# Chunk matmuls of a linear-attention layer reordered, with the k-feature by v sums in 128x32 tiles

## The diff under test

The sums of k features and v (`add_state`) are made in four 128x32 tiles of the array instead of two 128x64 ones, with twice the matmuls; they go into the MLP's two PSUM banks with semaphores of their own. Where a sequence runs beside an MLP, TensorE's order per chunk is now: half a tile of the MLP, the transposes, the projection of the chunk before, probs with v for both halves, the sums, the state with q features for both halves, and the scores of the next chunk for both halves. VectorE's order in these passes becomes residual, sums, state, first mask half, divide, second mask half. The pass without an MLP keeps its old order.

```diff
@@ -56,24 +56,33 @@
 
 
 def use_score(c, half, odd):
-    return [(24, 26), (30, 33), (37, 40), (45, 48)][c][half] + odd
+    return (24, 30, 37, 44)[c] + 2 * half + odd
 
 
 def use_kf(c, half):
-    return (28, 35, 43)[c] + half
-
-
-def use_sum(c):
-    return (32, 39, 47)[c]
+    return (28, 34, 41)[c] + half
 
 
 def use_proj(c):
-    return (42, 50, 51, 52)[c]
-
-
-BANK = [n % RING for n in range(52)] + [3]
+    return (36, 43, 48, 49)[c]
+
+
+BANK = [n % RING for n in range(24)] + [0, 1, 2, 3, 0, 1,
+                                        2, 3, 0, 1, 2, 3, 0,
+                                        1, 2, 3, 0, 1, 2, 3,
+                                        0, 1, 2, 3, 0, 3]
 TURNS = [BANK.count(b) for b in range(RING)]
 NTH = [BANK[:n].count(BANK[n]) for n in range(len(BANK))]
+
+FIRST_ORDER = list(range(30)) + [30, 31, 32, 33, 34, 35, 37, 38, 39, 40, 36, 41, 42, 44, 45, 46, 47, 43, 48, 49]
+FIRST_NTH = [[BANK[m] for m in FIRST_ORDER[:FIRST_ORDER.index(n)]].count(BANK[n]) for n in range(len(BANK))]
+
+
+def nth(n, seq):
+    return FIRST_NTH[n] if isinstance(seq, int) and seq == 0 else NTH[n]
+
+
+SUM_BANK = (1, 1, 0)
 F_RING = 2
 F_XT, F_L1, F_L2 = 0, 6, 6 + HT
 
@@ -491,11 +502,10 @@
                             act.activation(kf[:, c % 2, 4 * half:4 * half + 4, :].rearrange("p g f -> p (g f)"),
                                            ring[BANK[n]][:, :], ACT.Copy).then_inc(ring_drained[BANK[n]], 1)
                         if c == 0:
-                            n = use_sum(0)
-                            filled(act, n, a)
+                            act.wait_ge(sum_filled, a * (TT - 1) + 1)
                             act.activation(state[:, :, :].rearrange("p g c -> p (g c)"),
-                                           ring[BANK[n]][:, 0:PAIRS * 2 * HD], ACT.Copy
-                                           ).then_inc(ring_drained[BANK[n]], 1)
+                                           fring[SUM_BANK[0]][:, 0:PAIRS * 2 * HD], ACT.Copy
+                                           ).then_inc(sum_drained, 1)
                     if a is not None:
                         guess_inverse(c, a)
                     if f is not None and c in (0, 2):
@@ -703,11 +713,10 @@
                 nc.vector.stream_shuffle(den[:, :], den_ba[:, 1, :], SWAP).then_inc(den_ready, 1)
 
             def grow_state(c, a):
-                n, before = use_sum(c), use_sum(c - 1)
-                filled(dve, n, a)
-                dve.wait_ge(ring_drained[BANK[before]], a * TURNS[BANK[before]] + NTH[before] + 1)
+                dve.wait_ge(sum_filled, a * (TT - 1) + c + 1)
+                dve.wait_ge(sum_drained, a * (TT - 1) + c)
                 flat = state[:, :, :].rearrange("p g c -> p (g c)")
-                tt(flat, ring[BANK[n]][:, 0:PAIRS * 2 * HD], flat, ALU.add).then_inc(ring_drained[BANK[n]], 1)
+                tt(flat, fring[SUM_BANK[c]][:, 0:PAIRS * 2 * HD], flat, ALU.add).then_inc(sum_drained, 1)
 
             def divide(c, a, steps):
                 dve.wait_ge(inv_guessed, a * TT + c + 1)
@@ -819,7 +828,7 @@
                     for half in range(2):
                         mask(0, half, a)
                 for c in range(TT):
-                    if a is not None:
+                    if f is None:
                         if c < TT - 1:
                             mask(c + 1, 0, a)
                         take_sums(c, a, steps)
@@ -827,10 +836,21 @@
                             if c:
                                 grow_state(c, a)
                             mask(c + 1, 1, a)
+                        divide(c, a, steps)
+                        if c:
+                            residual(c - 1, a, steps)
+                    elif a is not None:
+                        if c:
+                            residual(c - 1, a, steps)
+                        take_sums(c, a, steps)
+                        if 0 < c < TT - 1:
+                            grow_state(c, a)
+                        if c < TT - 1:
+                            mask(c + 1, 0, a)
                         if c < TT - 1 or not beside:
                             divide(c, a, steps)
-                        if c:
-                            residual(c - 1, a, steps)
+                        if c < TT - 1:
+                            mask(c + 1, 1, a)
                     if f is not None and c in (0, 2):
                         hidden(6 + c // 2, f)
                 last = a is not None and not more
@@ -1005,7 +1025,7 @@
                                    ident[:, :])
                     ins.then_inc(ring_filled[BANK[n]], 1)
 
-            def causal_sum(c, half, a):
+            def within(c, half, a):
 
 
                 if half == 0:
@@ -1021,28 +1041,34 @@
                     heads = slice(2 * HD * odd, 2 * HD * (odd + 1))
                     for j in range(4):
                         ins = mm(o_ps[odd][32 * j:32 * j + 32, half, :], v[:, c, 4 * half + j, heads],
-                                 probs[:, 2 * half + odd, j, :], start=True, stop=(c == 0))
-                if c:
-                    for j in range(4):
-                        p = 4 * half + j
-                        for odd in range(2):
-                            part = slice(FD * odd, FD * (odd + 1))
-                            ins = mm(o_ps[odd][32 * j:32 * j + 32, half, :], state[part, p, :],
-                                     feat[part, p, 0, c * P:(c + 1) * P], start=False, stop=True)
+                                 probs[:, 2 * half + odd, j, :], start=(half == 0), stop=(c == 0 and half == 1))
+                if c == 0 and half:
+                    ins.then_inc(o_filled, 1)
+
+            def before(c, half, a):
+
+                for j in range(4):
+                    p = 4 * half + j
+                    for odd in range(2):
+                        part = slice(FD * odd, FD * (odd + 1))
+                        ins = mm(o_ps[odd][32 * j:32 * j + 32, half, :], state[part, p, :],
+                                 feat[part, p, 0, c * P:(c + 1) * P], start=False, stop=(half == 1))
                 if half:
                     ins.then_inc(o_filled, 1)
 
-            def add_state(c, a):
+            def add_state(c, f, a):
                 for half in range(2):
                     taken(use_kf(c, half), a)
-                n = use_sum(c)
-                bank_free(n, a)
+                if c and SUM_BANK[c] == SUM_BANK[c - 1]:
+                    pe.wait_ge(sum_drained, a * (TT - 1) + c)
+                elif f is not None:
+                    f_taken(F_L1 + (5, None, 6)[c], f)
                 for p in range(PAIRS):
-                    for hl in range(2):
-                        part = slice(FD * hl, FD * (hl + 1))
-                        ins = mm(ring[BANK[n]][part, 2 * HD * p:2 * HD * (p + 1)], kf[:, c % 2, p, part],
+                    for part in range(4):
+                        hl, rows = part // 2, slice(32 * part, 32 * part + 32)
+                        ins = mm(fring[SUM_BANK[c]][rows, 2 * HD * p:2 * HD * (p + 1)], kf[:, c % 2, p, rows],
                                  v[:, c, p, 2 * HD * hl:2 * HD * (hl + 1)], start=True, stop=True)
-                ins.then_inc(ring_filled[BANK[n]], 1)
+                ins.then_inc(sum_filled, 1)
 
             def project_out(c, a):
                 n = use_proj(c)
@@ -1054,6 +1080,41 @@
                 ins.then_inc(ring_filled[BANK[n]], 1)
 
             halves = (range(HT // 2), range(HT // 2, HT))
+
+            def chunks_alone(a):
+                for c in range(TT):
+                    if c < TT - 1:
+                        turn_kf(c, a)
+                    for half in range(2):
+                        within(c, half, a)
+                        if c:
+                            before(c, half, a)
+                        if c < TT - 1:
+                            if half:
+                                add_state(c, None, a)
+                            scores(c + 1, half, a)
+                    if c:
+                        project_out(c - 1, a)
+
+            def chunks_beside(f, a):
+                for c in range(TT):
+                    if c == 2:
+                        pe.wait_ge(sum_drained, a * (TT - 1) + 2)
+                    hidden1(6 + c // 2, f, halves[c % 2])
+                    if c < TT - 1:
+                        turn_kf(c, a)
+                    if c:
+                        project_out(c - 1, a)
+                    for half in range(2):
+                        within(c, half, a)
+                    if c < TT - 1:
+                        add_state(c, f, a)
+                    if c:
+                        for half in range(2):
+                            before(c, half, a)
+                    if c < TT - 1:
+                        for half in range(2):
+                            scores(c + 1, half, a)
 
             def sequence(f, a, following):
                 if a is not None:
@@ -1081,23 +1142,13 @@
```

(38 more changed lines are left out.)

## What the kernel has to compute

```python
def step(carry, inp):                     # one chunk of 128 tokens
    kv_state, k_state = carry
    q_ch, k_ch, v_ch = inp
    kv_prod = jnp.einsum('bhtf,bhtd->bhtfd', k_ch, v_ch)
    kv_cur = jnp.cumsum(kv_prod, axis=2) + kv_state[:, :, None]
    k_cur = jnp.cumsum(k_ch, axis=2) + k_state[:, :, None]
    ctx = jnp.einsum('bhtf,bhtfd->bhtd', q_ch, kv_cur)
    den = jnp.maximum(jnp.einsum('bhtf,bhtf->bht', q_ch, k_cur), 1e-06)
    out_ch = ctx / den[..., None]
    return ((kv_cur[:, :, -1], k_cur[:, :, -1]), out_ch)
...
x = layernorm(x + attn(x))
x = layernorm(x + ffn(x))
```

## Where the time went without the edit

| what | value |
|---|---|
| time, median of 3 runs | 1401.86 us (1401.74 to 1401.91) |
| profiled execution, its own time and its span | 1402.52 us, 1400.8 us |
| busy share: TensorE, VectorE, ScalarE | 97%, 77%, 38% |
| TensorE's share of the chain that ended last | 94% |
| the chunk stage of one middle sequence, chain of waits | 715.03 to 746.63 us, no wait in it |
| two blocks of probs with v and two of state with q in a chunk, chain of waits | 0.57 and 0.38 us each |
| one mask operation of VectorE (L688) | 683 ns mean; two of them from 724.89 to 726.09 us |
| a divide (L714, L716, L719) | 726.09 to 727.34 us |
| adding to the state (L710) | 732.37 us, the next operation at 732.70 us |
| L994, L1023, L1030, L1043 busy in the whole span | 148.9, 82.5, 43.1, 54.0 us |

### One profiled run, no edit

One profiled execution on the slowest core, in us unless ns is written; L12 is line 12 of the kernel. 1 busy time (PEld: TensorE's weight loads), 2 busy tenths in 40 slices (PEclk: granted clock), 3 DMA queues, 4 the chain that ended last, 5 costly groups with the idle time before them and its releaser, 6 DMA issues.

```text
span 1400.8 us, 35810 instructions
## 1 busy us (share of the span) xinstructions
PE 1354.4 (97%) x14080; PEld 857.1 (61%) x14080; DVE 1083.0 (77%) x2334; ACT 538.8 (38%) x946; POOL 294.5 (21%) x527
## 2 busy tenths in 40 slices
PE   3989999999999999999999999999999999999987
PEld 2755756666575665757566575666757566575644
DVE  6877887878788787878878788787878878787853
ACT  1434253352524435253343525335252443425321
POOL 2412050502305031130502205050130503104010
PEclk9699999999999999999999999999999999999989
DMA  6100010100001010010101001010010101000000
GB/s 150 31 1 16 1 45 0 30 15 23 22 0 45 0 30 15 0 45 0 45 0 30 15 0 45 0 30 15 19 26 0 45 0 30 15 0 17 2 16 15
DMA packets 90068, 29.25 MB, mean 21 GB/s; under 512 B 71352, under 2 KB 89656, under 8 KB 90040
## 3 DMA queue, kind: packets, MB, share of 16 engines
q1 hardware_dynamic: 89632, 28.85, 8.6%
q10 hardware_dynamic: 408, 0.00, 0.0%
HBM read 20.45 MB, written 8.39 MB: 21 GB/s over the span
## 4 chain that ended last, share of the span: by engine, by line
PE 94%; DVE 4%; DMA 0%; ACT 0%; SPq 0%; issue 0%; DVEq 0%
PE fring L949 32%; PE ring L908 12%; PE ring L994 10%; PE fring L961 8%; PE ring L977 5%; PE o_ps L1023 5%; PE ring L1052 4%; PE o_ps L933 4%; PE fring L933 4%; PE ring L1043 3%; PE ring L1004 3%; PE o_ps L1030 2%; PE fring L918 1%; DVE probs L688 1%; DMA bqkv_sb<-in_bqkv 0%; DVE feat L814 0%
## 5 line engine op out<-in xcount | busy, mean ns | idle before, releaser
L949 PE MATMUL fring<-h,w 128*128 128x512 f16 x2048 | 465.2, 379 | 0.0
L949 PEld LDWEIGHTS fring<-h,w 128*128 128x128 f16 x2048 | 192.9, 98 | 228.7
L607 DVE SCALAR_TENSOR_TENSOR h<-fring,h 128x512 f16<-128x512 f32 x192 | 130.8, 688 | 136.6 <-ACT h L420 134.4
L384 POOL TENSOR_TENSOR y<-y,mv 128x512 f32<-128x512 f32 x30 | 31.2, 1039 | 934.9 <-DVE rs L856 865.9
L482 ACT ACTIVATE feat<-feat,cst 128x512 f32<-128x512 f32 x256 | 184.2, 721 | 106.5 <-DVE feat L814 106.5
L688 DVE TENSOR_TENSOR probs<-ring,causal 128x512 f32<-128x512 f32 x256 | 162.9, 683 | 76.4 <-PE ring L994 76.4
L814 DVE TENSOR_SCALAR feat<-ring,cst 128x512 f32<-128x512 f32 x256 | 189.3, 802 | 2.4 <-PE ring L977 2.4
L908 PE MATMUL ring<-wqkv_sb,xT 128*128 128x512 f32 (+1 forms) x512 | 174.1, 494 | 11.5 <-DMA bqkv_sb<-in_bqkv 11.5
L420 ACT ACTIVATE h<-fring 128x512 f16<-128x512 f32 x192 | 113.4, 591 | 156.8 <-PE fring L949 130.0
L994 PE MATMUL ring<-feat 64*128 64x128 f32 x2048 | 148.9, 286 | 0.3 <-DVE xres L728 0.2
L908 PEld LDWEIGHTS ring<-wqkv_sb,xT 128*128 128x128 f32 x512 | 97.7, 193 | 80.9 <-issue 74.9
(11 more groups left out here) (117 smaller groups left out, 1540.3 us busy)
## 6 DMA issues: line engine op xcount, KB each, us to landing
xb<-in_x SPq DMA_DIRECT2D x64, 128.0 KB, 3.5
x_land<-in_x SPq DMA_DIRECT2D x16, 512.0 KB, 3.4
out<-y SPq DMA_DIRECT2D x16, 512.0 KB, 3.0
h<-in_k SPq DMA_DIRECT2D x1, 1024.0 KB, 8.2
wqkv_sb<-in_Wqkv SPq DMA_DIRECT2D x1, 768.0 KB, 6.0
h<-in_k SPq DMA_DIRECT2D x1, 512.0 KB, 5.8
bqkv_sb<-in_bqkv SPq DMA_DIRECT2D x1, 384.0 KB, 6.2
om<-in_omega SPq DMA_DIRECT2D x16, 16.0 KB, 3.3
```

The source lines that it names most:

```text
L607: stt(dst, bank, 0.0 if relu else X_SCALE, hi, ALU.max if relu else ALU.mult, ALU.subtract).then_inc(taken, 1)
L949: ins = mm(fring[n % F_RING][:, :], w1[:, k, m * P:(m + 1) * P], h0[:, k, part, :], start=(k + part == 0), stop=(k == HT - 1 and part == 1))
```

## Timing with the edit

Slower: a run takes 0.74% more time than it did.

The changed kernel takes 1411.64 us (median of 4 runs, 1410.92 to 1412.24) against 1401.80 us, a ratio of 1.0074, 95% interval 1.0059 to 1.0089. The profiled execution took 1411.14 us with a span of 1409.3 us, 8.5 us over the span before.

The account below looks back on a forecast made before the run. TensorE, busy 97% of the span, was taken as the bound. The chunk stage went from 31.6 us to 29.1 without waits, plus 2.2 of waits: 31.3, -0.3 us in 15 passes, about -5 us: 1397 us, range 1380 to 1414.

Parts of the forecast that it names:

- -0.3 us in 15 passes: Chunk stage of a middle sequence: 31.3 us against 31.6, counted 15 times, about -5 us in all.
- The matmuls' own time without waits: Chunk stage on TensorE: about 29.1 us without new waits, from 31.6, by cheaper probs with v, state and sums.
- the gap of 0.20 us in the weight loads: TensorE: a change of tile shape leaves weight loads idle 0.20 us; a chunk with state has about two fewer.
- The pace of the doubled matmuls: Sums of k features and v: 64 loads of 32 columns at 7 to 14 ns each, 0.7 us for 1.06.
- Waits of 2.2 us a pass: TensorE waits for VectorE ahead of the third chunk's projection, 1.0 us, and the fourth's, 1.2 us; second chunk spared.
- VectorE's row of 5.8 us: From the end of a chunk's sums, VectorE takes sums, state, three masks and divide: 5.8 us with latency.
- TensorE's 4.8: TensorE's work meanwhile: two score blocks, half an MLP tile and the transposes, 4.8 us; 3.9 ahead of the fourth chunk.
- The strongest way to the other side: Doubled matmuls of the sums not below 18 ns, 1.15 us a block: stage 32.6 us, 1417 us; slower 0.32.

## Looking back

### Why the prediction was wrong

It forecast 1397 us, about 5 us faster; the time is 1411.64 us, about 10 slower. The main cause: the new order of TensorE's work puts it behind VectorE's row of sums, state, masks and divide for 2.7 us in each of the 15 passes with an MLP, which uses up all that the tiles and the joined blocks save there; and the one pass without an MLP, whose order was kept, loses 5.1 of the 8.5 us by which the span grew, to projections that wait for a PSUM bank. With the tiles alone, in the old order, the kernel took 1383.70 us against 1401.44; with the new order and its banks but the old tiles 1424.23 us; with the changed kernel's banks dealt out in the first pass's own order 1405.47 us. The sum held -4.5 us and the span grew by 8.5. The 13.0 us between them are 5.1 in the first pass, 4.5 in the chunk stages (0.3 us was forecast in each of 15 and none came), 2.4 in the rest of the 14 middle passes and 1.0 after them.

1. **"-0.3 us in 15 passes" as the whole sum. This step failed.** It counted only the passes whose order changes, and put the first pass at nothing without a reason. The tables of banks changed for the first pass as well: there a projection got the bank of the last score block ahead of it, whose mask comes last in VectorE's row. TensorE's projections (L1078) waited 4.7 us in two places for the mask (L698), and none before. Behind the first of these waits the clock was half as fast: the granted clock is 0.52 of full speed from 70.5 to 74 us of the changed kernel, the 1.2 GHz level, after 2.25 us of idle time, and 1.00 in that stretch before. (The kernel before has such a stretch too, later: 0.50 from 84.2 to 90 us, after a wait of 4.64 us.) The windows of the changed kernel (us, busy time and count of each engine, granted clock, DMA share, GB/s) and its timeline show it:

```profile
68.00:70.50 2.50, 0.25 (x7) 0.09 (x3) 2.50 (x7) 0.93 (x2) 0.00 (x0) 1.00 0.00 0
70.50:74.00 3.50, 3.50 (x12) 2.73 (x12) 1.88 (x5) 0.60 (x1) 0.00 (x0) 0.52 0.00 0
```

```profile
70.50 1.89 PE L1078 MATMUL ring<-wout_sb,ctxT 128*128 128x256 f32 x4 [2.25 <-DVE probs L698]
...
72.18 1.91 PE L1024 MATMUL ring<-ident,feat 128*128 128x128 f32 x8
```

   At the full clock the same blocks, a projection and the transposes (L1024), take 1.13 and 1.04 us. With its own order of banks in that pass the wait is gone, and 6 us of the 10 with it.

2. **The matmuls' own time without waits, 29.1 us for 31.6.** The total was nearly right, 31.59 us less 2.7 of waits is 28.9, but in part by luck, for its terms missed in opposite ways. Both blocks of probs with v came to 1.01 to 1.05 us where 0.8 was estimated, the state's to 0.60 to 0.68 for 0.6, the sums to some 0.56 for 0.7. The joined blocks of scores, 1.99 us for 2.18, gained without a term of their own; all scores together went from 148.9 to 135.0 us busy. The estimate took the gap of 0.20 us in the weight loads for lost time. Joining the two blocks of probs with v saved 0.13 us (1.14 to 1.01), joining the state's 0.08 (0.76 to 0.68). Nor does every change of tile shape have the gap: the kernel before has none between the 64-column sums, whose loads end at 730.86 us, and the scores, whose loads begin at 730.91. Weight loads of the state's block (L1054) in the changed kernel, first behind the sums, then behind probs with v:

```profile
744.33 0.40 PEld L1054 LDWEIGHTS o_ps<-feat,state 64*32 64x32 f32 x32
...
752.34 0.40 PEld L1054 LDWEIGHTS o_ps<-feat,state 64*32 64x32 f32 x32 [0.20 <-issue]
```

   The Trainium skill, page "TensorEngine Tiling (Array Packing)", section "Key Properties", says that changing the tiling mode, though not the tile, drains TensorE. The trace agrees in part: a gap of 0.20 us where the state's 64x32 tiles follow the 128x32 tiles of probs with v, none between probs with v and the sums, which share a shape, but none either where the state's tiles follow those sums.

3. **The pace of the doubled matmuls, 7 to 14 ns a load.** Right: 0.74 us for 64 loads, of which one takes 109 ns, so they start 10.0 ns apart, (0.74 - 0.109) / 63. The Trainium skill, page "TensorEngine Tiling (Array Packing)", section "Key Properties", says that tiles can load and multiply in parallel, with which this agrees. The Trainium skill, page "TensorE: Matmul & The Clock Gate", section "The mechanism", has a weight load overlap with running matmuls only where the row group differs; here four tiles of the same 128 rows differ in columns alone, and the loads still followed each other at 10.0 ns while their matmuls took 196 ns. The measurement decides.

4. **Waits of 2.2 us a pass, from VectorE's row of 5.8 us against TensorE's 4.8.** The mechanism was right: TensorE waits for VectorE's row in the third and the fourth chunk. One place was not named: the third chunk waits 0.77 us for the state ahead of the MLP's tile, whose bank the sums had taken, and 0.36 more ahead of the projection, 1.13 for the 1.0 forecast. The fourth waits 1.45 us where 1.2 was forecast, and the second chunk, forecast as spared, 0.14, so the term was half a microsecond too small. VectorE's row was as forecast (5.8 us, 735.93 to 741.73); TensorE's was 4.7 us for 4.8 and 3.7 for 3.9, since the joined scores took 1.99 us. With the divide two operations shorter the kernel took 1380.53 us, so these waits are what the passes pay. They cancelled the gain of the matmuls to the last tenth: the stage is 31.6 us before and after.

5. **What lies outside the chunk stage.** It was taken as unchanged and is 0.17 us longer a pass, 2.4 us in 14. 0.10 us of it is the MLP's output (7.09 us for 6.99), which now stands directly behind a block of another tile shape. Another 0.08 is at the last block of feature matmuls, 1.23 us for 1.15, with 0.06 of idle time that the profile gives to nothing.

6. **The strongest way to the other side** was named as a slow pace of the doubled matmuls, at 1417 us. The time ended on that side, but by the waits and the first pass, not by the matmuls, which were faster than assumed. The range of 1380 to 1414 us held the time; the direction did not.

What follows the first scores of the last pass with attention adds 1.0 us. 1.34 us of idle time ahead of its last state matmuls, which the profile gives to nothing, is there in the changed kernel and in the two variants of it that keep both the order and the tiles (other banks in the first pass, a shorter divide), and not in the two that have only the order or only the tiles. What it is stays open.

### What to carry to other kernels

Where one engine bounds a kernel and another stands 77% busy beside it, an order that joins like blocks must be priced with the other engine's row between handover and return: here it saved some 1.4 us of TensorE's time in a pass and opened 2.6 us of waits (with the old tiles, where a pass grew by 1.23 us). TensorE's order and VectorE's were changed together and never run apart, so which of the two has to be put right is open. A part of a change that shortens work in place (the tiles, 1.3% by themselves) is worth timing without the rest. When a table of buffers is dealt out anew, walk every path that uses the table, the prologue as well: banks dealt in another path's order cost 5.1 us there, more than the 2.4 us of 14 passes of the loop.

### What the runs showed of the hardware that was not expected

- A projection behind a wait takes 1.10 to 1.13 us in the chain, one that follows without a wait behind blocks of its own shape 0.87. Its weights are then loaded ahead: with the shorter divide a projection's loads start at 716.23 us while the transposes run to 716.51, and behind a wait they start only as it ends (741.70, its matmuls 741.73). By these figures I estimate that each wait ahead of a projection costs about 0.25 us beyond itself. In the old order, behind the scores and without a wait, it took 1.06 us.
- After a wait of 2.25 us the granted clock was 0.52 for the next 3.5 us; with waits of 1.45 us in the middle passes it stayed at 1.00 (721 to 753 us).
- The instruction queue moved 141 packets in the changed kernel, 21 before. With the tiles alone it moved 141 as well, and that kernel was 18 us faster than the kernel before, just what its shorter blocks account for, so no loss by it shows there.
